# An LSTM recurrence whose loop body holds four groups of 64 steps in place of one

## The diff under test

The loop over 32 groups becomes a loop over 8 turns, in whose body the code of a group is written out four times, on all three engines. The group's number `c` is worked out from the turn's. The loop of the DMA queue (30 groups, and two behind it) is as before.

```diff
+UNROLL = 4
...
# ScalarE
-            with act.Fori(0, NGROUP) as c:
-
-                for t in range(GROUP):
...
+            with act.Fori(0, NGROUP // UNROLL) as turn:
+                for u in range(UNROLL):
+                    c = turn * UNROLL + u
+
+                    for t in range(GROUP):
...
# VectorE
-            with dve.Fori(0, NGROUP) as c:
-
-                for t in range(GROUP):
...
+            with dve.Fori(0, NGROUP // UNROLL) as turn:
+                for u in range(UNROLL):
+                    c = turn * UNROLL + u
+
+                    for t in range(GROUP):
...
# TensorE
-            with pe.Fori(0, NGROUP) as c:
-
-                for t in range(GROUP):
...
+            with pe.Fori(0, NGROUP // UNROLL) as turn:
+                for u in range(UNROLL):
+                    c = turn * UNROLL + u
+
+                    for t in range(GROUP):
...
```

More of the change, by code:

```diff
@@ new lines, in _ @@
+            with act.Fori(0, NGROUP // UNROLL) as turn:
+                for u in range(UNROLL):
+                    c = turn * UNROLL + u
+                    for t in range(GROUP):
+                        done = act_done[place(t)[0]]
+                        for what, g in ACT_ORDER:
+                            lo, hi = SLICES[g]
+                            if what == "gates":
+                                wait_dve(act, t, ("sum", g))
+                                act.activation(gc[:, lo:hi, 0:6], pre[:, lo:hi, 0:6], ACT.Tanh, scale=unscale_half)\
+                                    .then_inc(done, 1)
+                            elif what == "sig":
+                                wait_dve(act, t, ("sum", g))
+                                act.activation(gc[:, lo:hi, 8:10], pre[:, lo:hi, 6:8], ACT.Sigmoid, scale=unscale)\
+                                    .then_inc(done, 1)
+                            else:
+                                wait_dve(act, t, ("cell", g))
+                                act.activation(tanh_c[:, lo:hi, :], gc[:, lo:hi, 6:8], ACT.Tanh, scale=0.5)\
+                                    .then_inc(done, 1)
+                        if t in (1, 2):
+                            store_y(c, t - 1)
+                        for q in STORES.get(t, ()):
+                            store_xw(c, q)
@@ new lines, in _ @@
+            with dve.Fori(0, NGROUP // UNROLL) as turn:
+                for u in range(UNROLL):
+                    c = turn * UNROLL + u
+                    for t in range(GROUP):
+                        s, i = place(t)
+                        row, next_row = t % INJECT, (t + 1) % INJECT
+                        for what, g in DVE_ORDER:
+                            lo, hi = SLICES[g]
+                            cols = GATES * NC * (hi - lo)
+                            if what == "tr":
+                                wait_gates(dve, t, g)
+                                ins = dve.transpose(turned_gates[:, lo * P:lo * P + cols], ps8[:, g, 0:cols])
+                            elif what == "sum":
+                                wait_dve(dve, t, ("tr", g))
+                                rows = gates_rows[:, lo * GATES:hi * GATES]
+                                ins = dve.tensor_tensor(
+                                    pre[:, lo:hi, :].rearrange("p k (g b) -> p (k g) b", b=BATCH),
+                                    rows[:, :, 4 * row:4 * row + 2], rows[:, :, 4 * row + 2:4 * row + 4], ALU.add)
+                            elif what == "mul":
+                                wait_act(dve, t, ("gates", g))
+                                ins = dve.scalar_tensor_tensor(uv[:, lo:hi, :], gc[:, lo:hi, 0:4], 1.0, gc[:, lo:hi, 4:8],
+                                                               ALU.add, ALU.mult)
+                            elif what == "cell":
+                                wait_dve(dve, t, ("mul", g))
+                                ins = dve.scalar_tensor_tensor(gc[:, lo:hi, 6:8], uv[:, lo:hi, 2:4], 0.5,
+                                                               uv[:, lo:hi, 0:2], ALU.mult, ALU.add)
+                            elif what == "high":
+                                wait_act(dve, t, ("sig", g), ("tanh", g))
+                                ins = dve.scalar_tensor_tensor(
+                                    h_cols[:, lo:hi, next_row, 4 * next_row:4 * next_row + 2], gc[:, lo:hi, 8:10],
+                                    H_SCALE, tanh_c[:, lo:hi, :], ALU.mult, ALU.mult)
+                            elif what == "h":
+                                wait_act(dve, t, ("sig", g), ("tanh", g))
+                                if t == 0:
+                                    dve.wait_ge(hist_read, c + 1)
+                                ins = dve.tensor_tensor(hist[:, lo:hi, :, t], gc[:, lo:hi, 8:10], tanh_c[:, lo:hi, :],
+                                                        ALU.mult)
+                            else:
+                                wait_dve(dve, t, ("high", g), ("h", g))
+                                ins = dve.scalar_tensor_tensor(
+                                    h_cols[:, lo:hi, next_row, 4 * next_row + 2:4 * next_row + 4], hist[:, lo:hi, :, t],
+                                    H_SCALE, h_cols[:, lo:hi, next_row, 4 * next_row:4 * next_row + 2],
+                                    ALU.mult, ALU.subtract)
+                            ins.then_inc(dve_done[s], 1)
+                        if i == 1:
+                            o = 1 - s
+                            dve.memset(scrap[:, 8:9], 0.0).then_inc(pe_gates[o], -HALF * n_pe)
+                            dve.memset(scrap[:, 9:10], 0.0).then_inc(act_done[o], -HALF * n_act)
+                            dve.memset(scrap[:, 12:13], 0.0).then_inc(dve_done[o], -HALF * n_dve)
@@ new lines, in _ @@
+            with pe.Fori(0, NGROUP // UNROLL) as turn:
+                for u in range(UNROLL):
+                    c = turn * UNROLL + u
+                    for t in range(GROUP):
+                        s, i = place(t)
+                        seen_k, seen_g, waited = set(), set(), -1
+                        if t % INJECT == 0:
+                            wait_dve(pe, t - 1, *(("tr", g) for g in range(NG)))
+                            inject(c, t)
+                        for at, (g, kg) in enumerate(PE_ORDER):
+                            waits = [("low", kg)] if kg not in seen_k else []
+                            if g not in seen_g:
+                                waits.append(("tr", g))
+                            newest = max([DVE_ORDER.index(w) for w in waits], default=-1)
+                            if newest > waited:
+                                wait_dve(pe, t - 1, *waits)
+                                waited = newest
+                            seen_k.add(kg)
+                            seen_g.add(g)
+                            lo, hi = SLICES[g]
+                            for k in range(*SLICES[kg]):
+                                for part in range(2):
+                                    last = at == LAST[g] and k == SLICES[kg][1] - 1 and part == 1
+                                    for j in range(NJ):
+                                        ins = pe.matmul(ps8[32 * j:32 * j + 32, g, 0:(hi - lo) * P],
+                                                        h_cols[:, k, t % INJECT, :],
+                                                        whm_of[:, k, part, j, lo:hi, :],
+                                                        start=False, stop=last, tile_position=(0, 32 * j),
+                                                        skip_group_check=True)
+                                        if last and j == NJ - 1:
+                                            ins.then_inc(pe_gates[s], 1)
+                        if t == 0:
+                            turn_rows(c)
+                        elif t - XW_FIRST < XW_PIECES * XW_MMS:
+                            project(c, t - XW_FIRST)
```

## The program it belongs to

```python
def reference(x, cond, W_f, b_f, W_i, b_i, W_h, b_h, Wx, Wh, b):
    # layer 0
    f = sigmoid(x @ W_f.T + b_f); i = sigmoid(x @ W_i.T + b_i)
    s = f + i + 1e-8
    log_cumprod = cumsum(log(f / s + 1e-8), axis=1)
    scaling = exp(log_cumprod[:, -1:] - padded[:, :-1])      # padded: a zero row, then log_cumprod
    hidden = cumsum(scaling * (i / s) * (x @ W_h.T + b_h), axis=1) + exp(log_cumprod) * cond[:, None]
    x = x + hidden
    # layer 1
    xW = x @ Wx + b
    def step(h, c, xw_t):
        a = xw_t + h @ Wh                                    # (2, 2048)
        i, f, o = sigmoid(a[:, :512]), sigmoid(a[:, 512:1024]), sigmoid(a[:, 1024:1536])
        c = f * c + i * tanh(a[:, 1536:])
        return o * tanh(c), c
    return x + all the h of the 2048 steps
```

## Where the time went without the edit

| what | before |
|---|---|
| time, median of 3 runs | 7603.44 us (7600.91 to 7603.91) |
| profiled execution: its time / its span | 7612.79 us / 7610.6 us |
| TensorE matmuls busy | 5553.7 us (73%), 206857 instructions |
| VectorE busy | 5873.0 us (77%), 43694 instructions |
| ScalarE busy | 2756.7 us (36%), 18896 instructions |
| chain that ended last | VectorE 53%, TensorE 43%, issue 4% |
| mean granted TensorE clock | 0.986 |

### Profiler output for the unedited kernel

The page is one execution under the profiler, slowest core; times in us unless marked ns, Lnnn a source line. Parts: engine busy times, 40 slices in busy tenths (PEclk is TensorE's granted clock), DMA queues, the critical chain, the costliest instruction groups (busy, mean ns, idle before and its releaser), DMA issues.

```text
span 7610.6 us, 478139 instructions
## 1 busy us (share of the span) xinstructions
PE 5553.7 (73%) x206857; PEld 4384.7 (58%) x206857; DVE 5873.0 (77%) x43694; ACT 2756.7 (36%) x18896; POOL 62.9 (1%) x38
## 2 busy tenths in 40 slices
PE   8877777777777777777777777777777777777776
PEld 4345555555555555555565555565555555555555
DVE  6977777777777777777777777777777777777777
ACT  2123333333333333333333333333333333333333
POOL 0110000000000000000000000000000000000000
PEclk9989999999999999999999999999999999999999
DMA  2000000000000000000000000000000000000000
GB/s 83 0 28 9 6 8 9 7 9 9 9 6 8 9 7 9 9 9 6 9 9 7 9 9 9 6 9 9 7 9 9 9 6 9 9 7 9 9 9 7
DMA packets 83020, 78.19 MB, mean 10 GB/s; under 512 B 69941, under 2 KB 69961, under 8 KB 79689
## 3 DMA queue, kind: packets, MB, share of 16 engines
q1 hardware_dynamic: 80674, 45.63, 2.2%
q10 hardware_dynamic: 40, 0.01, 0.0%
HBM read 19.94 MB, written 8.39 MB: 4 GB/s over the span
## 4 chain that ended last, share of the span: by engine, by line
DVE 53%; PE 43%; issue 4%; DMA 0%; ACT 0%; DVEq 0%; SPq 0%; ACTq 0%
PE ps L702 34%; DVE work L533 22%; DVE pre L537 8%; DVE gc L546 7%; DVE uv L542 6%; PE ps L661 4%; DVE work L561 3%; DVE work L557 2%; PE ps L615 2%; DVE work L550 2%; PE ps L650 1%; DVE pair_a L465 1%; PE ps L670 0%; DMA work<-in_x_dram 0%; DVE work L489 0%
## 5 line engine op out<-in xcount | busy, mean ns | idle before, releaser
L702 PE MATMUL ps<-wh_parts,work 128*32 128x256 f16 (+1 forms) x196608 | 4029.5, 238 | 1818.3 <-DVE work L561 1817.5
L702 PEld LDWEIGHTS ps<-wh_parts,work 128*32 128x32 f16 x196608 | 3579.1, 97 | 2511.6 <-DVE work L561 2404.1
L533 DVE STREAM_TRANSPOSE work<-ps 128x128 f32<-128x128 f32 (+1 forms) x6144 | 1983.7, 348 | 1474.3 <-PE ps L702 1474.1
L374 ACT ACTIVATE gc<-pre 128x6 f32<-128x6 f32 (+1 forms) x6144 | 1253.4, 204 | 4334.8 <-DVE pre L537 4334.8
L382 ACT ACTIVATE tanh_c<-gc 128x2 f32<-128x2 f32 (+1 forms) x6144 | 1220.5, 199 | 104.2 <-DVE gc L546 26.6
L561 DVE SCALAR_TENSOR_TENSOR work<-work 128x2 f16<-128x2 f32 (+1 forms) x6144 | 979.1, 159 | 70.8
L546 DVE SCALAR_TENSOR_TENSOR gc<-uv 128x2 f32<-128x2 f32 (+1 forms) x6144 | 961.5, 156 | 70.8
L557 DVE TENSOR_TENSOR work<-gc,tanh_c 128x2 f32<-128x2 f32 (+1 forms) x6144 | 978.3, 159 | 34.0 <-PE ps L670 26.2
L378 ACT ACTIVATE gc<-pre 128x2 f32<-128x2 f32 (+1 forms) x6144 | 964.6, 188 | 0.0
L550 DVE SCALAR_TENSOR_TENSOR work<-gc,tanh_c 128x2 f16<-128x2 f32 (+1 forms) x6144 | 963.2, 157 | 0.3
L542 DVE SCALAR_TENSOR_TENSOR uv<-gc 128x4 f32<-128x4 f32 (+1 forms) x6144 | 921.9, 150 | 0.0
(11 more groups left out here) (73 smaller groups left out, 848.9 us busy)
## 6 DMA issues: line engine op xcount, KB each, us to landing
work<-xT SPq DMA_DIRECT2D x66, 256.0 KB, 3.0
work<-in_x_dram SPq DMA_DIRECT2D x8, 1024.0 KB, 6.4
out_dram<-work SPq DMA_DIRECT2D x64, 128.0 KB, 2.3
wx_sb<-in_L_cond_Wh_dram SPq DMA_DIRECT2D x1, 4096.0 KB, 16.9
wx_sb<-in_L_cond_Wx_dram SPq DMA_DIRECT2D x4, 1024.0 KB, 4.9
wh_parts<-in_L_cond_W_f_dram SPq DMA_DIRECT2D x1, 1024.0 KB, 5.6
wh_parts<-in_L_cond_W_i_dram SPq DMA_DIRECT2D x1, 1024.0 KB, 8.1
wh_parts<-in_L_cond_W_h_dram SPq DMA_DIRECT2D x1, 1024.0 KB, 10.3
```

Of the source, the lines that this page charges most:

```text
L374: act.activation(gc[:, lo:hi, 0:6], pre[:, lo:hi, 0:6], ACT.Tanh, scale=unscale_half)\
L533: ins = dve.transpose(turned_gates[:, lo * P:lo * P + cols], ps8[:, g, 0:cols])
L702: ins = pe.matmul(ps8[32 * j:32 * j + 32, g, 0:(hi - lo) * P], h_cols[:, k, t % INJECT, :], whm_of[:, k, part, j, lo:hi, :], start=False, ...
```

## Timing with the edit

Run time went down by 1.5%.

| what | before | four groups in the body |
|---|---|---|
| time, median | 7602.5 us (7600.91 to 7603.91, 4 runs) | 7489.24 us (7487.15 to 7490.86, 4 runs) |
| ratio, 95% interval | | 0.9852 [0.984, 0.9863] |
| profiled execution: its time / its span | 7612.79 / 7610.6 us | 7490.86 / 7488.7 us |
| TensorE matmuls busy | 5553.7 us | 5510.0 us |
| VectorE / ScalarE busy | 5873.0 / 2756.7 us | 5867.4 / 2754.9 us |

The kernel is 113.3 us faster, 4.7 us for each of the 24 returns of the loop that are gone (4.3 to 5.1 us by the interval). A return is the branch from the end of the body back to its start; a seam is the place between two groups, and an inner seam one of the 24 that now lie inside the body, where no engine goes back. The work is the same: 206857 matmuls, 43694 VectorE and 18896 ScalarE instructions in both.

The account below looks back on a forecast made before the run. The prediction took the TensorE-VectorE hand-over of each step as the bound: 24 returns x 4.87 us = 117 us, and 7603.4 - 117 = 7486 us. It predicted 7487 us, range 7475 to 7510 us.

Parts of the forecast that it names:

- Time lost at a seam is lost to the end: In the recurrence TensorE and VectorE hand each step over, so time either loses between two 64-step groups is never regained.
- The price of a return, 4.87 us from one seam: At TensorE's loop turn: 3.13 + 0.46 us at the injection, 1.28 us in 96 matmuls; 24 returns give 117 us.
- The slow matmuls are a fallen clock, and the idle time makes it fall: At the seam, injection (0.46 us) and 96 matmuls (1.28 us) lose time because the clock fell while TensorE idled.
- VectorE's and ScalarE's returns lie under TensorE's and go with it: At the loop's turn the other two engines' returns are covered by TensorE's and vanish with it; no separate size given.
- The register arithmetic, at most 0.3 us at each inner seam, 7 us: Added arithmetic for the group's number and longer code: estimated at most 0.3 us for each of 24 inner seams, 7 us.
- The way to the other side: Inner seams keep their idle time, caused by arithmetic and register waits: about 7611 us; chance 0.05 for within 0.2%.

## Review

### Why the prediction was right, and where its terms were off

The prediction was 7487 us and the time 7489.24 us. The main cause of the 113 us is TensorE's standing still at each return of its loop, together with the half clock that goes with it. Before, 31 injections (the matmuls that open a group) stood 3.74 us each behind the branch that goes back (115.9 us in all); now 7 do, at 3.97 us each. At the 24 inner seams, those between two groups of one body, the injection waits 0.52 us. That the forecast came within 3 us is in part luck: the interval around the gain is some 9 us wide to either side, and medians of the kernel before in later jobs were 7605.73 and 7607.64 us.

**Time lost at a seam is lost to the end.** Right. With idle time of the same length (3.82 us) put into the 24 inner seams by a wait for VectorE in place of a return, the kernel took 7607.35 us against 7607.64 us of before in the same job: all that had been won was gone.

**The price of a return, 4.87 us from one seam.** The prediction added up 3.13 us of idle time and 1.74 us of slow matmuls. The size was near. The periods from one group's turning of the rows to the next average 222.17 us in the trace of before and are 217.01 us between two inner seams of after, so the traces give 5.16 us; the timed runs give 113.3 / 24 = 4.72 us, with 4.3 to 5.1 us as the interval. The profiled execution of before was 10 us slower than the median of its timed runs, which may be why the traces give more. Of the 5.16 us, 3.22 are idle time (3.74, less the 0.52 us for which an inner seam waits for VectorE). 0.2 us lie in the group's second step, whose matmuls take 2.15 us behind a return of VectorE and 1.95 us otherwise, also where ScalarE alone returns: this piece was missing from the sum. The remaining 1.7 us are slow matmuls. A single seam is a thin base: over the 31 seams of before the injection and the 96 matmuls behind it were slower by 1.31 to 2.54 us, 1.64 us on average, and the seam that was read, with 1.72 us, happened to lie near the average.

**The slow matmuls are a fallen clock, and the idle time makes it fall.** Right, and it had a rival that the trace of before alone could not put down, since the instructions behind a branch might themselves come late. The kernel with idle time and no return settles it: in one such seam the 96 matmuls took 3.31 us at a granted clock of 0.50 for most of their time, against 1.95 us at 1.00, and all 24 such seams were slow, by 1.54 us on average. The prediction has the clock fall while TensorE idled. That is so in 21 of the 31 seams of before, where it was at 0.50 before the first matmul; in the seam that the prediction read it was still at 1.00 then, and fell about half a microsecond after it. The Trainium skill, in "TensorE: Matmul & The Clock Gate", section "What's actually happening", says that TensorE is throttled by default and that its activity releases the throttle; the two levels of the granted clock in these traces, 1.00 and 0.50, agree.

**VectorE's and ScalarE's returns lie under TensorE's and go with it.** Right as said, but it hides the part that matters most for the change: TensorE's and VectorE's had to go together. With TensorE alone unrolled the kernel took 7542.19 us and kept 65 us of the gain; with the other two alone, 7600.85 us, a ratio of 0.999 [0.9981, 1.0]. The two add up to some 72 us, not to 113: VectorE's return, 2.9 us of idle time that nothing releases, comes onto the path as soon as TensorE's is gone. ScalarE's does not: with it looping and the other two unrolled the kernel took 7488.86 us. So the gain is TensorE's returns and, behind them, VectorE's; unrolling ScalarE brought nothing measurable. No run left VectorE alone looping.

**The register arithmetic, at most 0.3 us at each inner seam, 7 us.** Too much, and not in the sum either: 7603.4 - 117 = 7486 us leaves it out, and with it the sum would be 7493 us. An inner seam's injection waits 0.52 us, the other injections 0.42 us on average: 0.1 us more, 2.4 us over 24 seams. The step was sized from no row.

**The way to the other side: the idle time is the arithmetic's and the waits' on registers, and stays at the inner seams.** Out. The same waits and the same arithmetic stand in the 24 inner seams, and their idle time is 0.52 us.

Why does a return cost microseconds? The code comes from memory in every turn: one group's body in 32 turns and four groups' body in 8 turns moved 27.31 and 26.66 MB on the queue that serves TensorE. Where TensorE's 24 returns went, 40 packets of 16.4 KB fewer came on this queue, and none fewer where only the other engines were unrolled. The Trainium skill, in "Runtime: NRT & Kernel Launch", section "Instruction fetch mechanics", says that prefetch is sequential and that a taken branch to a page outside the current window must fetch that page before anything goes on. The packets agree with it, and so does the branch that falls through in 0.08 us. That the stall is this fetch was argued and not shown: no run changed the fetch alone.

### What to carry to other kernels

Price a loop's return from the trace and not from the length of its branch: look for idle time that nothing releases at the first instruction of the body, add what the clock loses behind it, and multiply by the turns that go. Take the average over many returns, since one can be off by a microsecond. Where several engines loop in step, each pays its own return at the same time, so unroll every one whose return is longer than its slack; doing one alone shows only the difference to the next. An idle stretch ahead of TensorE can cost more than its length: those of about 3.8 us in these runs cost about half as much again in slow matmuls (1.64 us on 3.22 us of added idle time).

### What the runs showed of the hardware

- A taken branch of a loop held TensorE for 3.46 to 3.98 us (medians of three body lengths), and VectorE stood for 2.97 us behind its own in one seam, 2.9 us on average. ScalarE stood for 2.5 us before it went on, 1.91 us at a seam without a return. TensorE's branch record holds this time; VectorE's (59 ns) and ScalarE's (45 ns) do not. The Trainium skill, in "Advanced Engine Details and Errata", section "Control Flow Timing", has about 108 ns for a compare-and-branch; the trace's 0.08 us for the branch that falls through is near it, the 3.84 us of those that go back are not, and the measurement decides.
- The stop is not in order of the body's length: 3.84 us for one group, 3.46 for two, 3.98 for four.
- At every return of before and of after the granted clock fell to 0.50, but not at the same moment. In 21 of the 31 seams of before and 1 of the 7 of after it had fallen before the first matmul; in the others it was still 1.00 then and fell within 1.3 us. In before the matmuls behind a return were slower by 1.31 to 2.54 us, in all.
